# Order of work on ScalarE and VectorE in the key projection of a cross-attention kernel

## What was changed

The load of the key bias, 1,024 separate elements of 4 bytes, goes from SyncE's queue (behind the two halves of Wk) to ScalarE's queue, as the first thing there, and has a semaphore of its own. On ScalarE and VectorE the key results come as soon as Wk's second half has been split. The split of Wv's first half comes behind key result 0, that of its second half behind 2, those of Wq behind 5 and 7; the statistics of x come behind key result 1, seed and Newton step behind 3, and the normalisation behind 4 and 6.

```diff
--- before.py
+++ after.py
@@ -130,7 +130,7 @@
         best, mcol, first = (of_batch[:, i, :] for i in range(3))
         ps = [ctx.enter_context(nc.psum_tensor(f"p1_{i}", [P, 512], F32)) for i in range(8)]

-        bv_in = sem("bv_in")
+        bv_in, bk_in = sem("bv_in"), sem("bk_in")
         small_in, mask_in, ctx_in = sem("small_in"), sem("mask_in"), sem("ctx_in")
         raw_in = [sem(f"raw_in{i}") for i in range(3)]
         w_hi, wlo_pool, wlo_dve = sem("w_hi"), sem("wlo_pool"), sem("wlo_dve")
@@ -170,7 +170,6 @@
                         sp.wait_ge(wlo_dve, i - 2)
                     sp.dma_start(raw[i % 3], src).then_inc(raw_in[i % 3], 16)
                     if i == 1:
-                        sp.dma_start(bk_col[:, :], d["bk"].rearrange("(c p) -> p c", p=P), allow_slow_non_contiguous=True).then_inc(small_in, 16)
                         sp.dma_start(t["bq_col"][:, :], d["bq"].rearrange("(c p) -> p c", p=P), allow_slow_non_contiguous=True).then_inc(small_in, 16)
                         sp.dma_start(t["bo_row"][:, :], d["bo"].partition_broadcast(P)).then_inc(small_in, 16)
                     if i == 4:
@@ -178,10 +177,11 @@
                         sp.dma_start(bv_row, d["bv"].partition_broadcast(P)).then_inc(bv_in, 16)
                     if i == 2:
                         sp.dma_start(t["xa"], x_t[0]).then_inc(t["xa_in"], 16)
-                sp.wait_ge(small_in, 48)
+                sp.wait_ge(small_in, 32)

             @block.scalar
             def _(act):
+                act.dma_start(bk_col[:, :], d["bk"].rearrange("(c p) -> p c", p=P), allow_slow_non_contiguous=True).then_inc(bk_in, 16)
                 nc.scalar.preload_act_table_set("natural_log_exp_and_others")

                 def weight_hi(i):
@@ -207,11 +207,7 @@
                     act.wait_ge(ctx_t, c + 1)
                     nc.scalar.activation(c_h[:, c, :], ps[4 + c][:, :], ACT.Identity).then_inc(c_hi, 1)
                 weight_hi(1)
-                rsqrt_seed(act, 0)
-                weight_hi(2)
-                for j in range(TT):
-                    normalise(act, 0, j)
-                act.wait_ge(small_in, 48)
+                act.wait_ge(bk_in, 16)
                 for c in range(PAIRS):
                     act.wait_ge(k_mm, c + 1)
                     if c >= 4:
@@ -220,8 +216,13 @@
                                          bias=bk_col[:, c:c + 1]).then_inc(k_hi, 1)
                     if c:
                         store_keys(c - 1)
-                    if c in (1, 4, 6):
-                        weight_hi({1: 3, 4: 4, 6: 5}[c])
+                    if c in (0, 2, 5, 7):
+                        weight_hi({0: 2, 2: 3, 5: 4, 7: 5}[c])
+                    if c == 3:
+                        rsqrt_seed(act, 0)
+                    if c in (4, 6):
+                        normalise(act, 0, c - 4)
+                        normalise(act, 0, c - 3)
                 store_keys(PAIRS - 1)
                 for i in range(2 * B):
                     act.wait_ge(v_f, i + 1)
@@ -276,19 +277,20 @@
                 for c in range(DC):
                     dve.wait_ge(c_hi, c + 1)
                     nc.vector.tensor_tensor(c_l[:, c, :], ps[4 + c][:, :], c_h[:, c, :], ALU.subtract).then_inc(c_lo, 1)
-                statistics(dve, 0)
                 weight_lo(1)
-                rstd_newton(dve, 0)
-                weight_lo(2)
-                dve.wait_ge(small_in, 48)
+                dve.wait_ge(bk_in, 16)
                 for c in range(PAIRS):
                     dve.wait_ge(k_hi, c + 1)
                     if c >= 4:
                         dve.wait_ge(kv_out[c % 4], 32)
                     nc.vector.scalar_tensor_tensor(kout_l[:, c % 4, :], ps[c % 4][:, :], bk_col[:, c:c + 1],
                                                    kout_h[:, c % 4, :], ALU.add, ALU.subtract).then_inc(k_lo, 1)
-                    if c in (2, 5, 7):
-                        weight_lo(3 + c // 3)
+                    if c in (0, 2, 5, 7):
+                        weight_lo({0: 2, 2: 3, 5: 4, 7: 5}[c])
+                    if c == 1:
+                        statistics(dve, 0)
+                    if c == 3:
+                        rstd_newton(dve, 0)

                 def value_lo(i):
                     dve.wait_ge(v_hi, i + 1)
```

## What the kernel has to compute

```python
def reference(x, ctx, mask, Wq, bq, Wk, bk, Wv, bv, Wo, bo, W_r, W_k, W_v, mu_r, mu_k):
    # x (4, 2048, 512), ctx (4, 128, 512), 16 heads of 64, all float32
    h = layernorm(x)
    q = (h @ Wq + bq).reshape(4, 2048, 16, 64)
    k = (ctx @ Wk + bk).reshape(4, 128, 16, 64)
    v = (ctx @ Wv + bv).reshape(4, 128, 16, 64)
    a = softmax(where(mask, einsum('bmhd,bnhd->bhmn', q, k) / 8, -inf))
    x = x + einsum('bhmn,bnhd->bmhd', a, v).reshape(4, 2048, 1024) @ Wo + bo
    h = layernorm(x)
    prev = concatenate([zeros(4, 1, 512), h[:, :-1]], axis=1)
    xr, xk = mu_r * h + (1 - mu_r) * prev, mu_k * h + (1 - mu_k) * prev
    return x + sigmoid(xr @ W_r.T) * (square(relu(xk @ W_k.T)) @ W_v.T)
```

## The kernel as it stood

| what | us |
|---|---|
| median of 3 runs | 1909.94 |
| the profiled execution's own time | 1906.17 |
| its span | 1904.4 |
| TensorE busy (95% of the span) | 1818.6 |
| VectorE busy (70%) | 1326.8 |
| ScalarE busy (60%) | 1151.4 |
| GpSimd busy (50%) | 954.3 |
| start of part 2, in the timeline | 75.2 |
| TensorE busy in 20 to 30 us | 7.87 |
| TensorE busy in 30 to 40 us, at a granted clock of 0.66 | 6.79 |
| DMA share in 0 to 10, 10 to 20, 20 to 30 us | 0.68, 0.88, 0.60 |

### Profiler output for the unedited kernel

The page is one execution under the profiler, slowest core; times in us unless marked ns, Lnnn a source line. Parts: engine busy times, 40 slices in busy tenths (PEclk is TensorE's granted clock), DMA queues, the critical chain, the costliest instruction groups (busy, mean ns, idle before and its releaser), DMA issues. The chain is left out here.

```text
span 1904.4 us, 23852 instructions
## 1 busy us (share of the span) xinstructions
PE 1818.6 (95%) x8720; PEld 1432.7 (75%) x8720; DVE 1326.8 (70%) x1944; ACT 1151.4 (60%) x1735; POOL 954.3 (50%) x732
## 2 busy tenths in 40 slices
PE   6789999999999999999999999986999999999999
PEld 5567777777777777777777777765777778878877
DVE  5567677677676676776776766656768868868855
ACT  4376776776776767767767767664544544544542
POOL 2246666566566566666666666661232332332322
PEclk9899999999999999999999999998999999999999
DMA  8700101311201211012032011032111211211101
GB/s 271 247 21 10 61 29 46 95 40 51 67 18 51 80 49 62 29 40 68 27 97 67 18 51 40 13 128 89 45 45 45 89 45 45 81 52 45 67 23 45
DMA packets 89093, 118.42 MB, mean 62 GB/s; under 512 B 24592, under 2 KB 37264, under 8 KB 88976
## 3 DMA queue, kind: packets, MB, share of 16 engines
q1 hardware_dynamic: 84368, 108.49, 17.8%
q10 hardware_dynamic: 4608, 8.39, 1.2%
HBM read 74.40 MB, written 41.94 MB: 61 GB/s over the span
## 5 line engine op out<-in xcount | busy, mean ns | idle before, releaser
L762 POOL TENSOR_TENSOR e_l<-e,e_h 128x512 fp32r<-128x512 f32 x256 | 342.7, 1359 | 425.3 <-ACT e_h L695 425.3
L824 DVE TENSOR_REDUCE nmax<-pg 128x8 f32<-128x1024 f32 x128 | 156.3, 1221 | 238.4 <-PE pg L567 238.2
L49 PE MATMUL pq<-x_h,wq_h 128*128 128x512 f32 x512 | 215.2, 420 | 23.4 <-DVE x_l L813 23.4
L49 PE MATMUL py<-wo_h,o_h 128*128 128x512 f32 x500 | 205.3, 411 | 4.9 <-POOL o_l L766 4.9
L51 PE MATMUL pq<-x_h,wq_l 128*128 128x512 f32 x512 | 201.7, 394 | 0.0
L50 PE MATMUL pq<-x_l,wq_h 128*128 128x512 f32 x512 | 201.4, 393 | 0.0
L50 PE MATMUL py<-wo_l,o_h 128*128 128x512 f32 x500 | 198.2, 396 | 0.0
L51 PE MATMUL py<-wo_h,o_l 128*128 128x512 f32 x500 | 198.1, 396 | 0.0
L766 POOL TENSOR_TENSOR o_l<-o,o_h 128x512 fp32r<-128x512 f32 x128 | 165.6, 1294 | 22.6 <-ACT o_h L711 22.6
L779 POOL TENSOR_TENSOR xr<-stage,xr 128x512 f32<-128x512 f32 x124 | 159.7, 1288 | 22.4 <-ACT stage L717 22.3
L49 PEld LDWEIGHTS pq<-x_h,wq_h 128*128 128x128 f32 x512 | 96.4, 188 | 87.0 <-issue 65.6
(11 more groups left out here) (198 smaller groups left out, 4782.7 us busy)
## 6 DMA issues: line engine op xcount, KB each, us to landing
rows<-in_x_dram SPq DMA_DIRECT2D x16, 1024.0 KB, 5.8
xr<-in_x_dram SPq DMA_DIRECT2D x64, 256.0 KB, 2.8
x_scratch<-xr SPq DMA_DIRECT2D x64, 256.0 KB, 2.0
out_dram<-res SPq DMA_DIRECT2D x15, 1024.0 KB, 5.1
x<-x_scratch SPq DMA_DIRECT2D x12, 1024.0 KB, 7.6
rows<-x_scratch SPq DMA_DIRECT2D x4, 1024.0 KB, 7.9
wraw<-in_L_xattn_Wk_dram SPq DMA_DIRECT2D x2, 1024.0 KB, 9.3
wraw<-in_L_xattn_Wv_dram SPq DMA_DIRECT2D x2, 1024.0 KB, 8.0
```

Source lines behind the costliest of these rows:

```text
L49: nc.tensor.matmul(out, w_h, x_h, start=first, stop=False)
L762: nc.gpsimd.tensor_tensor(e_l[:, h, :], e32[:, h, :], e_h[:, h, :], ALU.subtract).then_inc(el_done, 1)
L824: nc.vector.tensor_reduce(nmax[:, :, at:at + 2], pg[:, :, :].rearrange("p i (j h k) -> p (i j) h k", j=TT // 2, h=2), axis=AX.X, op=ALU.ma ...
```

## Expected

Part 1 was taken as bound by TensorE once Wk's first half is split. From 1909.94 us, minus 5.34 of wait and 2.1 of slow clock, plus 1.8 of delay to Wk, came 1904.3 us, range 1901.8 to 1907.6.

## Measured

Run time stayed within half a per cent, down by 0.4%.

| | us |
|---|---|
| before, median of 6 runs | 1908.89 (1907.07 to 1910.62) |
| after, median of 6 runs | 1901.46 (1900.14 to 1902.02) |
| ratio | 0.996, 95% interval 0.9947 to 0.9972 |
| start of part 2, before and after | 75.23 and 68.50 |
| first key result on ScalarE, before and after | 31.53 and 20.28 |

A forecast was written before the change was run, and what follows sets the result against it.

The forecast's parts named there:

- TensorE's 5.34 us wait: In part 1's keys, TensorE stands until VectorE has read the first key bank; earlier reads should save all 5.34 us.
- the 2.1 us of slow clock behind it: Ten key matmuls after the wait took 4.38 us against 2.27 at full clock; the 2.1 us lost should go.
- the ten slow matmuls: TensorE's matmuls from 33.21 to 37.59 in part 1, said to take 4.38 us at a granted clock of 0.66.
- values, stores and barrier come earlier by the same amount: End of part 1: all three move up by the 7.4 us saved, and part 2, waiting for the barrier, starts earlier.
- the 1.8 us given back at the start: Key bias packets, now ahead of Wk, were to delay Wk's first half by about 1.8 us, at most 4.1.
- their queue's mean of 64 ns: Price per packet for the key bias load, giving at most 4.1 us of all engines for 1,024 packets.
- The way to no gain: Bias delays Wk by 4.1 us and crowded transfers from 30 to 50 us hold values 3 more: about 1909.6 us.

## Review

### Why the prediction was right in direction and too small

**The main cause.** ScalarE takes the first key result at 20.28 us instead of 31.53, because it no longer waits for x to be loaded and normalised first. Part 2 starts 6.73 us earlier for that, and the median falls from 1908.89 to 1901.46 us. With the new order alone, and the key bias left on its old queue, the kernel took 1900.33 us. With the bias moved alone and the old order kept it took 1906.24: SyncE then asked for x 3.9 us earlier, and part 2 started 1.7 us earlier. With everything new except that Wv's first half was still split ahead of the first key result, part 2 started at 69.66, so most of the 6.73 us comes from moving x out of the way.

**That TensorE's 5.34 us wait and the 2.1 us of slow clock behind it would both go: right.** (The clock of 0.66 given for the ten slow matmuls is the mean from 30 to 40 us; over these ten it was 0.50. The 2.1 us come from their durations and are not touched by it.) TensorE worked through keys and values without a gap, at a granted clock of 1.00, and ended 7.2 us earlier.

**That this wait was what the old kernel paid: half right.** The prediction called part 1 bound by TensorE and treated the wait as the only thing in the way. With the wait and the slow clock taken away alone (the later keys in four idle PSUM banks, the old order kept), TensorE ended 5.3 us earlier and the kernel took 1907.82 us, no measurable change: part 2 started 0.8 us earlier. With only TensorE's wait put back into the new kernel, 4.0 us and the slow clock, part 2 started 5.7 us later. So the old kernel had two waits side by side. Key result 4 needed TensorE's fifth group, which was held by the late read of bank 0 and came at 40.98. It also needed ScalarE, which had begun on the key results 11 us late, and the first of four output slots, held by the late store of key result 0. In the kernel with the idle banks these let it go at 40.07, ScalarE being ready at 38.06 and the slot 2.0 us later. Either side alone costs nearly the whole. The late first key result was behind both, so the change removed both. That the two sides were less than 1 us apart is luck for the forecast: the sum was made along one path and came near the truth because the other path was shortened as well.

**That values, stores and barrier come earlier by the same amount: nearly right (TensorE ended 7.2 us earlier, part 2 started 6.7 us earlier), but for another reason.** The prediction had TensorE carry them. It is the chain of ScalarE, VectorE and GpSimd, with the splits of Wo among the value results, that ends part 1. From the start of Wo's first split to part 2 it took 20.31 us before, 20.32 after and 20.26 where TensorE was done 11.56 us before part 2. With Wo's splits left out of that last kernel, part 2 started 3.9 us earlier, though TensorE ended 1.65 us later. The path adds up: key result 4 came 9.81 us earlier (40.98 to 31.17), and the 3.04 us of normalising x now stand between key result 4 and Wo's split; 9.81 - 3.04 = 6.77, and Wo's split began 6.74 us earlier.

**The step that failed is the 1.8 us given back at the start.** The 1,024 packets of 4 bytes were priced at their queue's mean of 64 ns, a mean over packets of 1,286 bytes (108.49 MB over 84,368). In the trace after, the first 20 us of DMA show what they took:

```profile
q10 hardware_dynamic: 1040, 0.00, 2.9%
```

2.9% of 16 engines in 20 us are 9.3 us of one engine, 9 ns a packet, or 0.6 us of all sixteen. What the start lost was less than the 1.8. Wk's first half was split at 11.71 instead of 11.25, and TensorE's first key matmul stood at 17.15 instead of 16.69, 0.46 us later in the profiled pair. Over all profiled kernels it is less still: that matmul stood at 17.15, 16.50, 16.53 and 17.02 in the four kernels with the bias ahead of Wk, and at 16.69, 16.50, 16.82 and 16.31 in four with it behind, 0.2 us of difference in the mean with a scatter of 0.6. The Trainium skill, "DMA: Bandwidth & Descriptors", section "Rules for kernel authors", says that a transfer whose last dimension is not contiguous becomes one descriptor per element. By that rule the 4 KB of the bias are 1,024 descriptors; the trace agrees, with 1,040 packets on that queue in its first 20 us.

**The size.** The forecast change was -5.6 us, the measured one -7.4. With 0.2 in place of 1.8 the same sum gives -7.2. The other part of the distance, 1909.94 - 1908.89 = 1.05 us, is the level of the kernel before, which came out lower over six runs than over the first three; without it 1904.3 would have been 1903.3. With both put right the sum is about 1901.6, already below the range's lower end of 1901.8, and the measured 1901.46 lies 0.3 us below that end.

**The way to no gain** that was feared, the bias delaying Wk by 4.1 us and crowded transfers holding the values by 3, did not come about. The DMA share was 1.05 from 30 to 40 us, and TensorE did not wait once in the keys and values.

### What to carry to other kernels

An idle time of the busiest engine is worth its length only if nothing else waits beside it for the same late event; ask what else that event releases (an output slot, a store), and take away the event's lateness, not one of its waits. An engine that takes results in program order should not have work ahead of them that hangs on a later load and that nobody needs yet. Price small packets by packets of their size, not by the mean of a queue that mostly carries large ones.

### What the runs showed of the hardware that was not expected

**VectorE stands still beside GpSimd in the value chain.** The subtraction of a value's low part took 0.68 us, but 2.29 where GpSimd was splitting Wo. The timeline of the kernel before, VectorE and then GpSimd:

```profile
55.21 0.68 DVE L295 TENSOR_TENSOR kout_l<-v,kout_h 128x512 fp32r<-128x512 f32 x1
...
58.02 0.68 DVE L303 TENSOR_TENSOR v<-p,ctxn 128x512 f32<-128x512 f32 x1
58.62 2.29 DVE L295 TENSOR_TENSOR kout_l<-v,kout_h 128x512 fp32r<-128x512 f32 x1
```

```profile
56.92 3.44 POOL L242 TENSOR_TENSOR wo_l<-wraw,wo_h 128x1024 fp32r<-128x1024 f32 x1 [6.28 <-ACT wo_h L189]
```

The slow one spans the second half of GpSimd's instruction. The VectorE instruction right before it (58.02), one of whose inputs is in PSUM, ran beside the same GpSimd instruction in 0.68 us. In the kernel without the splits of Wo no value subtraction took over 0.74 us. The Trainium skill, "SBUF — State Buffer", section "Who interferes with whom", says that VectorE and GpSimd share a pair of ports, that whoever comes first has it for the whole instruction, and that a VectorE instruction with two inputs in SBUF contends with a GpSimd instruction that reads SBUF. By that rule the subtraction, with two inputs from SBUF, waits for GpSimd's to end; the trace agrees, since it ended at 60.91, 0.55 us behind GpSimd's end at 60.36, a little under the 0.68 us of a free subtraction.

**Where the profiled pair lost 2.5 us again.** From the start of part 2 to SyncE's load of the next tile of x it took 138.58 - 75.23 = 63.35 us before and 132.99 - 68.50 = 64.49 after. The stretch of each kernel that lies 24.5 to 29.8 us into part 2, before and then after (its length, the busy time of TensorE, its weight loads, VectorE, ScalarE and GpSimd, the granted clock, the DMA share and GB/s):

```profile
100.00:105.00 5.00, 3.75 (x20) 2.94 (x21) 3.36 (x9) 2.12 (x2) 0.34 (x1) 1.00 0.01 2
```

```profile
93.00:98.00 5.00, 4.54 (x14) 3.30 (x15) 2.57 (x8) 2.12 (x2) 0.23 (x1) 0.51 0.00 0
```

It is the same part of the work, but the granted clock was 1.00 (2.4 GHz) before and 0.51, so almost wholly at 1.2 GHz, after. In the 5 us ahead of the stretch TensorE had been busy for 3.97 us before and for 3.18 after. Another 1.4 us went in the same way between the last load of x and the start of part 3 (192.23 us before, 193.63 after): in the last 30 us of that the granted clock was 0.94 before and 0.86 after, with TensorE busy for 20.3 us in both. The profile of the new order alone showed 63.95 and 193.05, that of the bias alone 63.38 and 192.39. The medians of the timed runs, 7.43 us apart, show no such loss beyond the 6.73 of part 1. Whether an earlier start of part 2 brings it on or whether it falls by chance stays open.
